# Local attention: minima of negated scores as the bias, q normalised with k, and a new order within a step

## The chip, the cores and the metric

The kernel runs on one core of one Trainium2 chip. The metric is the time of one execution on the device in microseconds, the median of several runs. TensorE (PE) does the matrix products and the transpositions, VectorE (DVE), ScalarE (ACT) and GpSimd (POOL) the elementwise work, SyncE (SP) issues most transfers. SBUF is the memory on the chip, PSUM the one that TensorE writes to.

## The reference, cut to what matters

A sequence of 4096 tokens of width 256 goes through a stack of two layers, a causal attention with 16 heads, and the same stack again. Every layer has a local attention and a gated MLP. The local attention is what the change touches; it runs four times (two layers, two calls). For 8 heads of width 64 and windows of 128 tokens it computes

```python
q = l2norm(q) * qs                     # per head; then k likewise
q, k = rotary_xpos(q, k)               # rotation, with a scale that grows along the sequence
sim = einsum('bhwid,bhwjd->bhwij', 8 * q, k)    # own window and the one before: 256 keys
sim = where(mask, -max, sim)           # causal, and not more than 128 back
out = einsum('bhwij,bhwjd->bhwid', softmax(sim), v)
x = x + out @ wo
```

The softmax subtracts the largest score of a row, takes exponentials and divides by their sum.

## The kernel before, in words

The tokens X stay in SBUF as 32 tiles of 128 tokens. `window_attention` walks over them, one tile a step, as a software pipeline: in the step of tile `cur`, TensorE makes the scores of `cur`, the output of the tile before (`prv`), the product with the q and k weights for the tile after the next (`nxt2`), and the product with the v weights for the next (`nxt`). Each engine has one `step` function, and the order of the lines in it is the order in which the engine works; semaphores hold the engines together. The helper `stepped` runs the first and the last steps written out and 28 of a stage in a loop, two steps to an iteration. The matrix product with the weights is split into high and low parts of the numbers, three products for one.

The order of a step, engine by engine:

- TensorE: turns q and k of `cur` (L210) and the shifted tokens `h` of `nxt2` (L219); turns the normalised probabilities of `prv` in four groups (L233); scores of `cur` (L247); probabilities by v (L260); q and k products (L195); output product of `prv` (L277); v product (L195 again). One PSUM ring of four banks takes the transposed tiles, the scores and the output product in turn. The first group of turned probabilities goes to the bank that held the output product of the step before, and so waits for `x_added` (L226); the fourth goes to the bank of the turned tokens and waits for `hT_split` (L230).
- ScalarE: copies q, k and h out of the ring (L301, L303, L306), then the turned probabilities (L310); the exponentials of `cur` with their row sums (L315), one instruction per head, the bias being `nbias` and the scale `rnorm`; squares of q and k for `nxt2` (L323).
- VectorE: the low part of hT (L342); eight instructions that add the mask to a head's scores and keep the row's maximum (L351); after every four of them `nbias`, minus the maximum times `rnorm` (L357); the copies of oT and v (L361, L365); reciprocals of the sums and the normalisation of the probabilities (L370, L373); the rotation of `nxt2`, whose products with cosines and sines go to `turned` (L383) and `crossed` (L387, L389); the output added into X (L393); the sum of squares `ssq` (L395).
- GpSimd: scales the rotation tables of the coming tile (L408); then for one tile the maximum of `ssq` with a small number (L421), the power -1/2 that makes `rnorm` (L425), `turned` plus `crossed` for k (L426) and for q (L429), and k by `rnorm` (L432). q isn't normalised here; its factor comes in as the scale of the exponentials.

At the end of a stage the last steps also prepare the MLP: statistics (L90), layer norm (L107), and on GpSimd the low parts of the MLP weights (L442, L445).

Of the kernel before, what the change touches and what calls it, by code (L numbers as in the profile page):

```python
# [10 lines left out]
ALU = mybir.AluOpType  # L11
# [28 lines left out]
NEG = -1e30  # L40
# [70 lines left out]
def window_attention(nc, m, sem, before):  # L111
# [3 lines left out]
    with ExitStack() as ctx:  # L115
# [24 lines left out]
        smax = sb("smax", [P, 2, WH])  # L140
        nbias = sb("nbias", [P, 2, WH])
# [49 lines left out]
        def _(pe):  # L191
# [7 lines left out]
            def step(pair, odd):  # L199
                cur, nxt, nxt2, prv = (tile_at(pair, before, odd, k) for k in (0, 1, 2, -1))  # L200
                is_cur, is_nxt, is_nxt2, is_prv = (exists(pair, odd, k) for k in (0, 1, 2, -1))
                is_prv2 = exists(pair, odd, -2)
                if is_cur:
# [8 lines left out]
                if is_nxt2:  # L212
                    pe.wait_ge(sem.h_in[nxt2.slot], 48 * nxt2.turn + 48)
                    if is_prv:
                        pe.wait_ge(sem.masked, WH * prv.count + 8)
                    elif is_nxt:
                        pe.wait_ge(sem.hT_split, nxt.count + 1)
                    for c in range(KC):
                        mm = nc.tensor.transpose(ring[:, HT, c * P:(c + 1) * P], h[:, nxt2.slot, c * P:(c + 1) * P], m.ident[:])  # L219
                    mm.then_inc(sem.hT_made, 1)  # L220
# [67 lines left out]
        def _(act):  # L288
            def step(pair, odd):
                cur, nxt, nxt2, prv = (tile_at(pair, before, odd, k) for k in (0, 1, 2, -1))  # L290
                is_cur, is_nxt, is_nxt2, is_prv = (exists(pair, odd, k) for k in (0, 1, 2, -1))
                if isinstance(pair, int) and 2 * pair + odd == NT - 1:
# [4 lines left out]
                    for chunks in W2_PIECES:  # L297
                        nc.scalar.copy(m.w2_parts[0][:, chunks], m.w2[:, chunks]).then_inc(sem.w2_high_made, 1)
                if is_cur:
# [4 lines left out]
                if is_nxt2:  # L304
                    act.wait_ge(sem.hT_made, nxt2.count + 1)
                    nc.scalar.copy(hT[0][:, nxt2.slot], ring[:, HT, 0:D].rearrange("p (c t) -> p c t", t=P)).then_inc(sem.hT_copied, 1)  # L306
# [23 lines left out]
        def _(dve):  # L330
            def step(pair, odd):
# [30 lines left out]
                if is_cur:  # L362
# [4 lines left out]
                    for half in range(2):  # L367
# [4 lines left out]
                        for head in range(k, k + 4):  # L372
                            nc.vector.tensor_scalar(probs[:, cur.slot, head], probs[:, cur.slot, head],  # L373
                                                    rsum[:, cur.slot, head:head + 1], None, ALU.mult).then_inc(sem.probs_normal, 1)
                if is_nxt2:
# [3 lines left out]
                    if is_nxt:  # L379
                        dve.wait_ge(sem.qk_rotated, nxt.count + 1)  # L380
                    raw = qkv_ps[:, 0:2].rearrange("p c (h d) -> p c h d", d=WD)
                    tab = rope[:, nxt2.slot].rearrange("p (c f) d -> p c f d", f=2)
# [1282 lines left out]
```

## Time and profile before

| | us |
|---|---|
| median of 3 runs | 5019.95 (5010.09 to 5020.31) |
| profiled execution | 5051.81 |
| its span | 5050.0 |
| PE busy | 4361.4 (86%) |
| DVE busy | 3809.5 (75%) |
| ACT busy | 2686.9 (53%) |
| POOL busy | 1232.7 (24%) |

The profile describes one execution, the one of 5051.81 us; its span runs from the first to the last instruction. An engine's busy share is over the whole span, in which the four stages of local attention, the four MLPs and the causal attention stand one after the other. In the rows, L351 is line 351 of the kernel, `out<-in` names what an instruction writes and reads, and the brackets say how long the engine sat idle before it and who released it. Where several equal instructions follow one another, a row of the timeline stands for all of them (x4) with the time from the first start to the last end; an instruction's time can overlap the start of the next, since the engines work as pipelines.

### The profile page before, as it was taken

How to read it: one execution, taken by the hardware profiler on the slowest of the kernel's cores; microseconds unless marked ns; L12 is line 12 of the kernel's file. 1: busy time of each engine (PE TensorE's matmuls, PEld its weight loads, DVE VectorE, ACT ScalarE, POOL GpSimd, SP SyncE). 2: the span in 40 equal slices, each digit the busy share in tenths (PEclk: the TensorE clock that was granted, in tenths of full speed). 3: DMA queues.
4: the chain of work that ended last, by engine and by line, in shares of the span. 5: the costliest groups of instructions: out<-in, count | busy, mean ns of one | idle time of the engine just before them, and what ended most of it. 6: DMA issues, size and time to landing. Idle time of an engine off the chain costs nothing. (4 is left out here: it accounts for less than half of the span.)

```text
span 5050.0 us, 100310 instructions
## 1 busy us (share of the span) xinstructions
PE 4361.4 (86%) x32256; PEld 2832.9 (56%) x32256; DVE 3809.5 (75%) x9274; ACT 2686.9 (53%) x5074; POOL 1232.7 (24%) x1285
## 2 busy tenths in 40 slices
PE   5888797888897499989989999997788889888887
PEld 4777686777674233333333333333577767677676
DVE  6888556888558688979878788894788855788855
ACT  5666334666333066757656566774466633566522
POOL 4454104445015100000000000003445400454400
PEclk9999899999999689989989898999899989999999
DMA  2001100001105322020220202001000110000012
GB/s 75 18 17 34 32 15 22 19 17 32 35 28 155 75 25 27 2 27 2 27 27 2 27 2 27 2 2 62 30 19 17 32 35 16 21 19 17 30 38 76
DMA packets 178541, 149.61 MB, mean 30 GB/s; under 512 B 22320, under 2 KB 173456, under 8 KB 176528
## 3 DMA queue, kind: packets, MB, share of 16 engines
q1 hardware_dynamic: 136144, 120.78, 10.3%
q10 hardware_dynamic: 42112, 25.17, 1.7%
q8 instruction: 162, 2.65, 0.2%
q14 instruction: 123, 1.01, 0.1%
HBM read 82.45 MB, written 29.88 MB: 22 GB/s over the span
## 5 line engine op out<-in xcount | busy, mean ns | idle before, releaser
L1223 ACT ACTIVATE d_probs<-d_st 128x1024 f32<-128x1024 f32 (+3 forms) x1152 | 1088.9, 956 | 584.5 <-PE d_st L1154 311.0
L1261 DVE TENSOR_REDUCE d_chunk_max<-d_s 128x1 f32<-128x512 f32 x1792 | 1150.8, 686 | 168.3 <-PE d_s L1123 146.7
L315 ACT ACTIVATE probs_s<-scores_s,nbias_s,rnorm_s 128x256 f32<-128x256 f32 x1024 | 601.0, 589 | 434.7 <-DVE nbias_s L357 434.5
L1178 PE MATMUL d_o<-d_probs,d_v 128*32 128x256 f32 (+1 forms) x8704 | 734.2, 404 | 4.7 <-ACT d_sums L1217 1.8
L1123 PE MATMUL d_s<-d_k,d_q 48*128 48x512 f32 (+3 forms) x2304 | 596.5, 514 | 143.9 <-DVE d_chunk_max L1261 67.0
L1123 PEld LDWEIGHTS d_s<-d_k,d_q 48*128 48x128 f32 x2304 | 230.1, 196 | 659.6 <-DVE d_chunk_max L1261 466.8
L351 DVE CUSTOM_DVE_ANT_0 scores_s<-ring_s,masks 128x256 f32<-128x256 f32 x1024 | 371.6, 417 | 264.3 <-PE ring_s L247 264.3
L1154 PE MATMUL d_st<-d_q,d_k 50*128 50x512 f32 (+3 forms) x2304 | 469.8, 403 | 17.9 <-issue 17.5
L233 PE MATMUL ring_s<-ident,probs_s 128*128 128x128 f32 x2048 | 263.7, 280 | 194.5 <-DVE tokens L393 181.0
L1304 POOL CAST d_max_parts<-d_neg_max 128x8 fp32r<-128x8 f32 x64 | 12.1, 189 | 1616.5 <-DVE d_neg_max L1266 1567.0
L425 POOL TENSOR_TENSOR rnorm_s<-ssq_s,minus_half 128x16 f32<-128x16 f32 x128 | 374.4, 2925 | 26.2 <-POOL ssq_s L421 25.6
L195 PE MATMUL qkv_ps_s<-wqkv_high_s,hT_high_s 128*128 128x512 f32 x768 | 348.0, 453 | 33.0 <-DVE hT_low_s L342 30.3
L1178 PEld LDWEIGHTS d_o<-d_probs,d_v 128*32 128x32 f32 x8704 | 176.7, 110 | 338.3 <-issue 217.5
L310 ACT COPY probsT_s<-ring_s 128x512 f32<-128x512 f32 x512 | 263.2, 600 | 192.9 <-PE ring_s L233 192.8
L566 ACT ACTIVATE gate_s<-ag_ps_s,b 128x512 f32<-128x512 f32 x192 | 132.1, 688 | 426.4 <-PE ag_ps_s L513 426.4
L233 PEld LDWEIGHTS ring_s<-ident,probs_s 128*128 128x128 f32 x2048 | 222.0, 142 | 236.7 <-issue 202.8
L513 PE MATMUL ag_ps_s<-mhT_high_s,w_high_s 128*128 128x512 f32 (+1 forms) x704 | 286.9, 408 | 46.7 <-DVE u_s L583 35.1
L583 DVE SCALAR_TENSOR_TENSOR u_s<-ag_ps_s,b,gate_s 128x512 f32<-128x512 f32 x192 | 143.8, 749 | 219.6 <-ACT gate_s L566 217.1
L195 PE MATMUL qkv_ps_s<-wqkv_high_s,hT_low_s 128*128 128x512 f32 x768 | 307.8, 401 | 0.0
L195 PE MATMUL qkv_ps_s<-wqkv_low_s,hT_high_s 128*128 128x512 f32 x768 | 307.6, 401 | 0.0
L277 PE MATMUL ring_s<-wo,oT_s 128*128 128x256 f32 x1024 | 264.9, 403 | 47.9 <-DVE oT_s L361 44.3
L373 DVE TENSOR_SCALAR probs_s<-probs_s,rsum_s 128x256 f32<-128x256 f32 x1024 | 293.3, 350 | 9.1
(144 smaller groups left out, 8600.5 us busy)
## 6 DMA issues: line engine op xcount, KB each, us to landing
rope_raw_s<-in_rope_dram SPq DMA_DIRECT2D x128, 128.0 KB, 3.4
parts_dram<-c_partsT ACTq DMA_DIRECT2D x32, 512.0 KB, 3.7
d_q<-parts_dram SPq DMA_DIRECT2D x42, 256.0 KB, 11.5
d_k<-parts_dram SPq DMA_DIRECT2D x42, 256.0 KB, 16.5
h_s<-tokens SPq DMA_DIRECT2D x128, 64.0 KB
mlp_h_s<-tokens SPq DMA_DIRECT2D x32, 256.0 KB
h_s<-tokens SPq DMA_DIRECT2D x128, 63.5 KB
mlp_h_s<-tokens SPq DMA_DIRECT2D x32, 254.0 KB
```

Of the source, the lines that this page charges most:

```text
L195: mm = nc.tensor.matmul(qkv_ps[:, j], hT[high_or_low[0]][:, slot, c], w[high_or_low[1]][:, c, j * INNER:(j + 1) * INNER], start=(n == 0), ...
L233: mm = nc.tensor.transpose(ring[:, PT[n], (2 * i + b) * P:(2 * i + b + 1) * P], probs[:, prv.slot, 2 * n + i, b * P:(b + 1) * P], m.ident[:])
L315: nc.scalar.activation(probs[:, cur.slot, head], scores[:, head], ACT.Exp, bias=nbias[:, cur.slot, head:head + 1], scale=rnorm[:, cur.slot ...
L351: nc.vector.tensor_tensor_reduce(out=scores[:, head], in0=ring[:, SC[n // 2][i], n % 2 * 2 * P:(n % 2 + 1) * 2 * P], in1=mask, scale=1.0, ...
L373: nc.vector.tensor_scalar(probs[:, cur.slot, head], probs[:, cur.slot, head], rsum[:, cur.slot, head:head + 1], None, ALU.mult).then_inc(s ...
L425: nc.gpsimd.tensor_tensor(rnorm[:, cur.slot], ssq[:, cur.slot], m.minus_half[:, 0:2 * WH], ALU.pow).then_inc(sem.rnorm_made, 1)
L513: mm = nc.tensor.matmul(ag_ps[0:rows, c % 2, half], w1[parts[0]][:, k, col:col + rows], hT_parts[parts[1]][:, k], start=(n == 0), stop=(n ...
L1123: nc.tensor.matmul(s_ps[:, (n + head) % BANKS, 0:w], q[rows(head, SROWS), b, t * P:(t + 1) * P], k[rows(head, SROWS), b, c * GW:c * GW + w ...
L1154: mm = nc.tensor.matmul(st[:, n % 2, head, col:GW], k[rows(head, MROWS), b, j * P:(j + 1) * P], q[rows(head, MROWS), b, g * GW + col:(g + ...
L1178: mm = nc.tensor.matmul(o_ps[32 * c:32 * c + 32, cols], vh[:, b, head, j0 + odd], probs[:, n % PROBS, head, cols], start=(j0 == 0 and half ...
L1223: nc.scalar.activation(probs[:, n % PROBS, :, col:GW], st[:, n % 2, :, col:GW], ACT.Exp).then_inc(exp_made, 1)
L1261: nc.vector.tensor_reduce(largest, s, AX.X, ALU.max).then_inc(s_read, 1)
```

## The change

The tables that rotate q carry the opposite sign, so TensorE makes negated scores, and the masks hold +1e30 (`FAR`) in place of -1e30. VectorE adds the mask and keeps the row's minimum, and ScalarE takes exp(-score + minimum): the minimum is the bias itself, and `nbias` is gone. This asks for scores with both factors in them, so GpSimd now multiplies q and k by `rnorm` in one instruction of 1024 elements, in place. Its order becomes: both additions, maximum, power, multiplication; VectorE's next rotation waits for the additions (`qk_joined`) and no longer for the multiplication. The sum of squares moves from the end of a step to the following step, behind the low part of hT. hT is turned and copied ahead of q and k. The addition into X stands between `turned` and `crossed`. ScalarE waits for each head's mask. In the causal stage, which reads one of the masks, a copy becomes a multiplication by -1.

The cuts below come in the order TensorE, ScalarE, VectorE, GpSimd, tables.

```diff
-                if is_cur:
-                    pe.wait_ge(sem.qk_rotated, cur.count + 1)
...
                 if is_nxt2:
                     pe.wait_ge(sem.h_in[nxt2.slot], 48 * nxt2.turn + 48)
...
+                if is_cur:
+                    pe.wait_ge(sem.qk_rotated, cur.count + 1)
...
                     for head in range(WH):
-                        if head % 4 == 0:
-                            act.wait_ge(sem.nbias_made, 2 * cur.count + head // 4 + 1)
+                        act.wait_ge(sem.masked, WH * cur.count + head + 1)
                         nc.scalar.activation(probs[:, cur.slot, head], scores[:, head], ACT.Exp,
-                                             bias=nbias[:, cur.slot, head:head + 1], scale=rnorm[:, cur.slot, head:head + 1],
+                                             bias=lowest[:, cur.slot, head:head + 1], scale=-1.0,
...
+                if is_nxt:
+                    dve.wait_ge(sem.squared, 2 * nxt.count + 2)
+                    nc.vector.tensor_reduce(ssq[:, nxt.slot], squares[:].rearrange("p c (h d) -> p (c h) d", d=WD), AX.X, ALU.add).then_inc(sem.ssq_made, 1)
...
-                                                       scale=1.0, scalar=-3e38, op0=ALU.add, op1=ALU.max,
-                                                       accum_out=smax[:, cur.slot, head:head + 1]).then_inc(sem.masked, 1)
-                        if head % 4 == 3:
-                            k = 4 * (head // 4)
-                            dve.wait_ge(sem.masked, WH * cur.count + head + 1)
-                            nc.vector.scalar_tensor_tensor(out=nbias[:, cur.slot, k:k + 4], in0=smax[:, cur.slot, k:k + 4], scalar=-1.0,
-                                                           in1=rnorm[:, cur.slot, k:k + 4], op0=ALU.mult, op1=ALU.mult).then_inc(sem.nbias_made, 1)
+                                                       scale=1.0, scalar=3e38, op0=ALU.add, op1=ALU.min,
+                                                       accum_out=lowest[:, cur.slot, head:head + 1]).then_inc(sem.masked, 1)
...
                     if is_nxt:
-                        dve.wait_ge(sem.qk_rotated, nxt.count + 1)
+                        dve.wait_ge(sem.qk_joined, nxt.count + 1)
                     nc.vector.tensor_tensor(turned...)
+                if is_prv:
+                    dve.wait_ge(sem.out_made, prv.count + 1)
+                    nc.vector.tensor_tensor(X[:, prv.place], X[:, prv.place], ring[:, OUT, 0:D], ALU.add).then_inc(sem.x_added, 1)
+                if is_nxt2:
                     nc.vector.tensor_tensor(cr[...])
-                if is_prv:
-                    dve.wait_ge(sem.out_made, prv.count + 1)
-                    nc.vector.tensor_tensor(X[:, prv.place], X[:, prv.place], ring[:, OUT, 0:D], ALU.add).then_inc(sem.x_added, 1)
-                if is_nxt2:
-                    nc.vector.tensor_reduce(ssq[:, nxt2.slot], ...)
...
+                pass_gate(pool, sem, sem.qk_read, cur.count + 1)
+                if exists(pair, odd, -1):
+                    pool.wait_ge(sem.qkT_made, 2 * last.count + 2)
+                nc.gpsimd.tensor_tensor(qk[:, 1], turned[:, 1], crossed[:, 1], ALU.add)
+                nc.gpsimd.tensor_tensor(qk[:, 0], turned[:, 0], crossed[:, 0], ALU.add).then_inc(sem.qk_joined, 1)
                 pass_gate(pool, sem, sem.ssq_made, cur.count + 1)
                 nc.gpsimd.tensor_scalar(ssq[:, cur.slot], ssq[:, cur.slot], 1e-24, None, ALU.max).then_inc(sem.ssq_kept, 1)
                 pool.wait_ge(sem.ssq_kept, cur.count + 1)
-                if exists(pair, odd, -2):
-                    pool.wait_ge(sem.probs_made, WH * last2.count + WH)
                 nc.gpsimd.tensor_tensor(rnorm[:, cur.slot], ssq[:, cur.slot], m.minus_half[:, 0:2 * WH], ALU.pow).then_inc(sem.rnorm_made, 1)
-                nc.gpsimd.tensor_tensor(turned[:, 1], turned[:, 1], crossed[:, 1], ALU.add).then_inc(sem.k_turned, 1)
...
-                nc.gpsimd.tensor_tensor(qk[:, 0], turned[:, 0], crossed[:, 0], ALU.add)
                 pool.wait_ge(sem.rnorm_made, cur.count + 1)
-                pool.wait_ge(sem.k_turned, cur.count + 1)
-                nc.gpsimd.tensor_tensor(qk[:, 1]..., turned[:, 1]..., rnorm[:, cur.slot, WH:2 * WH]..., ALU.mult).then_inc(sem.qk_rotated, 1)
+                pool.wait_ge(sem.qk_joined, cur.count + 1)
+                nc.gpsimd.tensor_tensor(qk[:]..., qk[:]..., rnorm[:, cur.slot]..., ALU.mult).then_inc(sem.qk_rotated, 1)
...
-    tables = np.stack([8.0 * cos * scale, 8.0 * sin * scale, cos / scale, sin / scale], 1)
+    tables = np.stack([-8.0 * cos * scale, -8.0 * sin * scale, cos / scale, sin / scale], 1)
```

## Rows read from the trace of the kernel before

**Rows 1.** Table by stretch, first attention stage: start, end, length, busy by engine (instructions), clock.
```profile
100.00:500.00 400.00, 357.45 (x2698) 290.17 (x2698) 338.94 (x972) 246.48 (x675) 198.22 (x161) 1.00 0.08 23
```

**Rows 2.** Source view of L393, 80 to 502 us: ns min/median/max, first and last start.
```profile
L393 DVE TENSOR_TENSOR tokens<-tokens,ring_s x29: 404/409/416, 85.9 to 501.4; 128x256 f32 x28, 128x256 f32<-128x256 f32 x1
```

**Rows 3.** Timeline of VectorE, one step: start us, length us, instruction, idle before.
```profile
308.44 0.41 DVE L393 TENSOR_TENSOR tokens<-tokens,ring_s 128x256 f32 x1
308.76 1.21 DVE L395 TENSOR_REDUCE ssq_s<-squares_s 128x16 f32<-128x1024 f32 x1
...
312.29 0.42 DVE L351 CUSTOM_DVE_ANT_0 scores_s<-ring_s,masks 128x256 f32<-128x256 f32 x1 [1.98 <-PE ring_s L247]
...
313.79 1.08 DVE L357 SCALAR_TENSOR_TENSOR nbias_s<-smax_s,rnorm_s 128x4 f32<-128x4 f32 x1
...
317.05 0.68 DVE L361 COPY oT_s<-o_ps_s 128x512 f32<-128x512 f32 x1
...
318.44 1.14 DVE L373 TENSOR_SCALAR probs_s<-probs_s,rsum_s 128x256 f32<-128x256 f32 x4
319.73 0.18 DVE L370 RECIPROCAL rsum_s<-psum_row_s 128x4 f32<-128x4 f32 x1
319.94 1.14 DVE L373 TENSOR_SCALAR probs_s<-probs_s,rsum_s 128x256 f32<-128x256 f32 x4
321.00 1.22 DVE L383 TENSOR_TENSOR turned_s<-qkv_ps_s,rope_s 128x1024 f32<-128x1024 f32 x1
322.14 0.68 DVE L387 TENSOR_TENSOR crossed_s<-qkv_ps_s,rope_s 128x512 f32<-128x512 f32 x1
...
323.33 0.41 DVE L393 TENSOR_TENSOR tokens<-tokens,ring_s 128x256 f32 x1
```

**Rows 4.** Timeline of TensorE in the same step.
```profile
308.99 2.03 PE L233 MATMUL ring_s<-ident,probs_s 128*128 128x128 f32 x16 [1.54 <-DVE tokens L393]
...
312.88 1.97 PE L260 MATMUL o_ps_s<-probsT_s,v_s 128*64 128x128 f32 x32
...
317.40 0.39 PE L195 MATMUL qkv_ps_s<-wqkv_high_s,hT_low_s 128*128 128x512 f32 x1
317.86 1.99 PE L277 MATMUL ring_s<-wo,oT_s 128*128 128x256 f32 x8
```

**Rows 5.** Source view of L357, all stages.
```profile
L357 DVE SCALAR_TENSOR_TENSOR nbias_s<-smax_s,rnorm_s x256: 161/855/6341, 61.1 to 4787.8; 128x4 f32<-128x4 f32 x128
```

**Rows 6.** Timeline of GpSimd in the same step as rows 3.
```profile
310.17 0.25 POOL L421 TENSOR_SCALAR ssq_s<-ssq_s 128x16 f32<-128x16 f32 x1 [7.25 <-DVE ssq_s L395]
310.68 2.93 POOL L425 TENSOR_TENSOR rnorm_s<-ssq_s,minus_half 128x16 f32<-128x16 f32 x1 [0.26 <-POOL ssq_s L421]
313.58 1.28 POOL L426 TENSOR_TENSOR turned_s<-turned_s,crossed_s 128x512 f32<-128x512 f32 x1
...
316.06 1.04 POOL L432 TENSOR_TENSOR qk_s<-turned_s,rnorm_s 128x512 f32<-128x512 f32 x1
317.06 0.74 POOL L408 TENSOR_TENSOR rope_s<-rope_raw_s,scales 128x256 f32<-128x256 f32 x1
```

**Rows 7.** Source view of L315, the exponentials, all stages.
```profile
L315 ACT ACTIVATE probs_s<-scores_s,nbias_s,rnorm_s x1024: 583/587/605, 61.7 to 4790.5; 128x256 f32<-128x256 f32 x171
```

**Rows 8.** Source view of L373, the normalisation, 3584 to 3600 us.
```profile
L373 DVE TENSOR_SCALAR probs_s<-probs_s,rsum_s x9: 340/349/825, 3584.9 to 3600.0; 128x256 f32<-128x256 f32 x9
```

**Rows 9.** Timeline of GpSimd early in the third stage.
```profile
3584.10 1.05 POOL L432 TENSOR_TENSOR qk_s<-turned_s,rnorm_s 128x512 f32<-128x512 f32 x1
3585.10 0.80 POOL L408 TENSOR_TENSOR rope_s<-rope_raw_s,scales 128x256 f32<-128x256 f32 x1
```

**Rows 10.** Timelines at the end of the first stage, VectorE and GpSimd.
```profile
521.53 6.19 DVE L357 SCALAR_TENSOR_TENSOR nbias_s<-smax_s,rnorm_s 128x4 f32<-128x4 f32 x1
...
517.60 6.58 POOL L442 TENSOR_TENSOR w_low_s<-w_s,w_high_s 128x693 fp32r<-128x693 f32 x4
```

**Rows 11.** Timeline of VectorE at the start of the first stage.
```profile
53.39 1.23 DVE L383 TENSOR_TENSOR turned_s<-qkv_ps_s,rope_s 128x1024 f32<-128x1024 f32 x1 [6.77 <-POOL qk_s L432]
```

More of the change, by code:

```diff
@@ L39 @@
 GW = GT * P
-NEG = -1e30
+NEG, FAR = -1e30, 1e30
 EPS = 1e-5
@@ L139, in window_attention @@
         scores = sb("scores", [P, WH, 2 * P])
-        smax = sb("smax", [P, 2, WH])
-        nbias = sb("nbias", [P, 2, WH])
+        lowest = sb("lowest", [P, 2, WH])
         probs = sb("probs", [P, 2, WH, 2 * P])
@@ L202, in step @@
                 is_prv2 = exists(pair, odd, -2)
-                if is_cur:
-                    pe.wait_ge(sem.qk_rotated, cur.count + 1)
-                    for c, slot in ((0, QT), (1, KT)):
-                        if is_prv:
-                            pe.wait_ge(sem.masked, WH * prv.count + 4 + 3 * c)
-                        for j in range(WH // 2):
-                            mm = nc.tensor.transpose(ring[:, slot, j * P:(j + 1) * P], qk[:, c, j * P:(j + 1) * P], m.ident[:])
-                        mm.then_inc(sem.qkT_made, 1)
                 if is_nxt2:
@@ L220, in step @@
                     mm.then_inc(sem.hT_made, 1)
+                if is_cur:
+                    pe.wait_ge(sem.qk_rotated, cur.count + 1)
+                    for c, slot in ((0, QT), (1, KT)):
+                        if is_prv:
+                            pe.wait_ge(sem.masked, WH * prv.count + 4 + 3 * c)
+                        for j in range(WH // 2):
+                            mm = nc.tensor.transpose(ring[:, slot, j * P:(j + 1) * P], qk[:, c, j * P:(j + 1) * P], m.ident[:])
+                        mm.then_inc(sem.qkT_made, 1)
                 if is_prv:
@@ L298, in step @@
                         nc.scalar.copy(m.w2_parts[0][:, chunks], m.w2[:, chunks]).then_inc(sem.w2_high_made, 1)
+                if is_nxt2:
+                    act.wait_ge(sem.hT_made, nxt2.count + 1)
+                    nc.scalar.copy(hT[0][:, nxt2.slot], ring[:, HT, 0:D].rearrange("p (c t) -> p c t", t=P)).then_inc(sem.hT_copied, 1)
                 if is_cur:
@@ L374, in step @@
                                                     rsum[:, cur.slot, head:head + 1], None, ALU.mult).then_inc(sem.probs_normal, 1)
+                raw = qkv_ps[:, 0:2].rearrange("p c (h d) -> p c h d", d=WD)
+                tab = rope[:, nxt2.slot].rearrange("p (c f) d -> p c f d", f=2)
                 if is_nxt2:
@@ L390, in step @@
                                             tab[:, :, 1, H:WD].unsqueeze(2).broadcast_to([P, 2, WH, H]), ALU.mult).then_inc(sem.qk_read, 1)
-                if is_prv:
-                    dve.wait_ge(sem.out_made, prv.count + 1)
-                    nc.vector.tensor_tensor(X[:, prv.place], X[:, prv.place], ring[:, OUT, 0:D], ALU.add).then_inc(sem.x_added, 1)
-                if is_nxt2:
-                    nc.vector.tensor_reduce(ssq[:, nxt2.slot], squares[:].rearrange("p c (h d) -> p (c h) d", d=WD), AX.X, ALU.add).then_inc(sem.ssq_made, 1)
             for n, (c, cols) in enumerate(W_PIECES):
@@ L410, in step @@
             def step(pair, odd):
-                cur, last, last2 = (tile_at(pair, before, odd, -k) for k in (0, 1, 2))
+                cur, last = (tile_at(pair, before, odd, -k) for k in (0, 1))
                 if exists(pair, odd, 1):
@@ L1281, in _ @@
             nc.vector.memset(past[:, 0:GW - P], 0.0).then_inc(past_set, 1)
-            nc.vector.tensor_copy(past[:, GW - P:GW], m.masks[:, 0, 0:P]).then_inc(past_set, 1)
+            nc.vector.tensor_scalar(past[:, GW - P:GW], m.masks[:, 0, 0:P], -1.0, None, ALU.mult).then_inc(past_set, 1)
             dve.wait_ge(past_set, 2)
@@ L1462 @@
 ATTENTION_SEMS = """h_in:2 rope_in:2 w_attn_in rope_made hT_made hT_copied qkT_made qkT_copied pT_made pT_copied
-    scores_made masked nbias_made probs_made rsum_made probs_normal o_summed oT_copied out_made x_added
-    qk_made v_made v_copied squared qk_read ssq_made ssq_kept rnorm_made k_turned qk_rotated window_cleared
+    scores_made masked probs_made rsum_made probs_normal o_summed oT_copied out_made x_added
+    qk_made v_made v_copied squared qk_read ssq_made ssq_kept rnorm_made qk_joined qk_rotated window_cleared
     w1_high_made mhT_high_made mhT_split
@@ L1477, in window_masks @@
     i, j = np.arange(P)[:, None], np.arange(P)[None, :]
-    own = np.where(j > i, NEG, 0.0)
-    past = np.where(j < i, NEG, 0.0)
+    own = np.where(j > i, FAR, 0.0)
+    past = np.where(j < i, FAR, 0.0)
     even, odd = np.concatenate([own, past], 1), np.concatenate([past, own], 1)
-    first = np.concatenate([own, np.full((P, P), NEG)], 1)
+    first = np.concatenate([own, np.full((P, P), FAR)], 1)
     return np.stack([even, odd, first], 1).astype(np.float32)
```

12 lines of the change are left out of this document (4 added, 8 removed).

## The prediction

> **What bounds the kernel now.** First the stage table: in a stretch of the first attention stage TensorE, VectorE, ScalarE and GpSimd are busy 357, 339, 246 and 198 of 400 us, at a granted clock of 1.00 (2.4 GHz) [rows 1]. No engine is full, so a loop of waits sets the pace. The additions into X say how much is at stake: the first 29 of a stage start from 85.9 to 501.4 us, 28 intervals of 14.84 [rows 2]; the step that I read is 14.89 long (308.44 to 323.33 [rows 3]). There are four such stages; all else of the kernel I leave as it is.
>
> Then the timelines of VectorE and TensorE over one step. The addition into X starts at 308.44; TensorE, which had sat idle 1.54 us for it, starts turning the probabilities at 308.99 [rows 3, 4]. The scores come 3.30 us later, and VectorE, idle 1.98 us for them, starts its masks at 312.29. From there it runs without a gap to the next X at 323.33 [rows 3]. So the loop is X, probabilities turned, scores, masks, `nbias`, the two copies, normalisation, rotation, X. It is VectorE's 11.04 us from mask to X, and 3.85 us through TensorE.
>
> Why `nbias` is so dear stands in the source view: on 4 elements it takes 161 ns at least, 855 in the median, 6341 at most [rows 5]. The GpSimd timeline explains it: the `nbias` of 313.79 ends at 314.87, just as the addition that GpSimd began at 313.58 ends (314.86) [rows 3, 6]. An instruction with two operands in SBUF waits for the running GpSimd instruction. The masks ran beside the power (310.68 to 313.61) with no stretching.
>
> **The change, part by part.**
>
> *Bias from the minima.* Both `nbias` instructions and their waits go. Eight masks need 8 x 0.345 = 2.76 us; 312.29 to 317.05 is 4.76 [rows 3]. Off the loop: 2.00 us. The trace shows only an add-and-maximum; I take add-and-minimum at the same price, with a bound above in the slower rival. The exponentials no longer wait for four heads and the bias: they start some 2.5 us sooner and, at 587 ns each in the median [rows 7], end about 5.3 us after the first mask. The second half's normalisation is VectorE's turn at 2.76 + 1.39 + 1.50 (318.44 to 319.94) = 5.65 us, so ScalarE is not late next. The copy of `oT` needs the sums that TensorE ends at 314.85, 2.56 us after the first mask [rows 4]: no wait either.
>
> *X amid the rotation.* The two `crossed` instructions, 1.19 us (322.14 to 323.33), go behind X: 1.19 us off the loop [rows 3]. `qk_read` comes 0.33 us later against X's old place; its takers have slack.
>
> *Sum of squares behind `hT_low`.* From behind X it goes to the next step, where VectorE has had 1.98 us idle. Behind X now stand `crossed` 1.19, `hT_low` and the sum 1.55 together: 3.07 with X's 0.33, under the 3.85 until the scores. Hidden, with 0.8 us to spare. A fourth transposition of probabilities asks for `hT_low` 1.5 us after the first; it is done about then.
>
> *hT first.* TensorE and ScalarE do the same work in another order; the q and k copies come 0.3 us later, needed by the second and third group of transpositions 0.5 and 1.0 us on. Cost nothing; with the cover gone at most 0.3 us a step.
>
> *GpSimd.* The two additions come first, then maximum, power, and one multiplication of 1024 elements in place of 512. VectorE's rotation now waits for the additions alone: never late in steady state.
>
> The VectorE loop without stalls: 0.55 (X to transposition) + 3.30 + 2.76 + 1.39 (copies, reciprocal: 317.05 to 318.44) + 2.56 (normalisation) + 1.14 (`turned`) = 11.70 us. TensorE's own work does not shrink: 14.89 less the 1.54 idle and 0.23 before the output product (the product before it starts at 317.40, spaced 0.23; the output product at 317.86 [rows 4]) is 13.12. By these two the period would be 13.12.
>
> **What I think is late next.** Normalisation has one large operand, but it too waits for GpSimd: in the first 16 us shown of the third stage nine of them take 349 ns in the median and 825 at most [rows 8]. The 825 is among the four that begin at 3584.9, beside a table scaling that ran 3585.10 to 3585.90 [rows 9]. In the old order GpSimd was done (317.80) before the first normalisation (318.44) [rows 3, 6]. In the new one, from X at 0: X 0.33, `crossed` 1.19, start of GpSimd 0.20 (the sum's end 309.97 to 310.17), two additions 2 x 1.24 (313.58 to 316.06), maximum to power 0.51, power 2.90, so the multiplication starts at 7.6. Its length is an estimate: 512 elements take 1.04 and 16 take 0.25 (the maximum), so 1024 take some 1.8; between 1.6 (at the slope from the table scaling, 256 in 0.74, to 512) and 2.3 (at the additions' pace, 1.28 for 512). It ends at 9.4, table scaling 0.74 later at 10.15 [rows 6]. Normalisation is ready at 0.55 + 3.30 + 2.76 + 1.39 = 8.0: inside the multiplication. One slips through between it and the table scaling; seven and a reciprocal follow, 7 x 0.264 (1.14 for four, the last 0.349 long) + 0.21 (319.73 to 319.94 [rows 3]) = 2.06, then `turned` 1.14. X to X: 0.33 + 1.19 + 0.20 + 2.48 + 0.51 + 2.90 + 1.80 + 0.74 + 2.06 + 1.14 = 13.35 us, above both 13.12 and 11.70. The ends: 13.12 (no stall) and 13.9 (the long multiplication).
>
> The Trainium skill, "SBUF — State Buffer", section "Who interferes with whom", has the rule behind this: the vector engine's tensor_scalar in its two-port mode and any instruction with two SBUF inputs share a port pair with GpSimd; who comes second waits for the whole instruction. By it 13.35; if it did not bear on the normalisation, 13.12. The 825 ns agrees with it. The same section says that a tensor_reduce never contends on trn2, which would cost the moved sum nothing; no row here has it beside a running GpSimd instruction.
>
> **The ends of a stage.** In the last full step `nbias` hangs 6.19 us (521.53 to 527.72) behind GpSimd's splitting of the MLP weights, which had begun at 517.60 [rows 10]. Without it the exponentials start at once, but the normalisations meet the splits until 527.7. From there some 1.5 us of them remain; before, it was eight exponentials of 0.587 [rows 7] and the last four normalisations, 6.0 us: 4.5 won. One short step before it wins about 1. At the start the second tile's rotation waited 6.77 us until 53.39 for the rotated k [rows 11]; now only for the additions, so the first scores come some 3 us sooner and the next step 2 more. Sum 10.5 a stage, between 5 and 14.
>
> **Sum.** (14.84 - 13.35) x 28 = 41.7; with 10.5 it is 52.2 a stage, 209 in four. The profiled execution took 5051.8 us (span 5050.0), 31.9 above the median of the runs, 5019.95; I take the saving over unchanged: 4843 profiled, 4811 as the median. The turned sign of tables and masks is made before the launch; the one instruction that turns it back for the causal stage replaces a copy.
>
> **Rivals.**
> 1. *TensorE is the bound.* Normalisation gets by GpSimd, or the multiplication is shorter: 13.12. For it: the 13.35 is 0.23 above, and the first normalisation there began at 3584.9, beside a multiplication that ran to 3585.15 [rows 9], and one of the four took only 340. Against: the 825. (14.84 - 13.12) x 28 = 48.2, with 10.5 a stage 235: 4785.
> 2. *The sum of squares is blocked too.* It would start at 1.93 beside the additions (1.72 to 4.20) and end at 5.3 in place of 3.1; the maximum waits for it, 1.3 us on the loop: 14.7, little gained but the ends, 30 to 60 us: 4975. For it: it reads SBUF alone, as `nbias`; against: one input, and no row shows it stretched (but none has it beside GpSimd).
> 3. *Slower: the minimum is not a single pass.* The loop without masks is 11.70 - 2.76 = 8.94; it passes 14.84 from 0.74 us a head. At three passes (1.03) the period is 17.2: 2.3 x 28 x 4 = 263, less 42 at the ends: 5240. For it: no row shows the minimum; against: the custom instruction takes the maximum in one pass at 0.345.
>
> **Chances.** Forecast (13.2 to 13.9) 0.58; rival 1 0.25; rival 2 0.08, of which 0.03 with nothing left; slower 0.06; 0.03 for a gain near 1% of other make. A change of under 0.2%, 10 us, cannot be told from none: faster 0.91, same 0.03, slower 0.06. The range takes in rival 1 with good ends and the long multiplication with poor ones: 4765 to 4890.
>
> **What would show it.** No `nbias`; X 13.1 to 13.9 us apart; TensorE's idle before the turning of probabilities 0.5 or less; the first normalisations of a step at 0.6 us or more, ending with GpSimd's multiplication or table scaling; masks still 0.345 apart; the sum of squares still 1.21. If normalisations stay at 349 ns, the period is TensorE's. If the sum of squares is stretched or masks take more than 0.42, the prediction is wrong.

## The result, and the profile after

The changed kernel takes 4816.68 us in the median of four runs (4803.36 to 4831.49), against 5017.28 (5010.09 to 5020.31) of the kernel before in four: a ratio of 0.9595, 95% interval 0.9569 to 0.9621. The forecast was 4811, in the range 4765 to 4890. The profiled execution took 4806.92 us, with a span of 4805.0.

**The pace.** In the source view, X is written from 79.4 us on, and the start of the 29th of the first stage is at 452.49: 28 intervals of 13.325 us, against 14.84 [rows 2]. The other three stages have 13.326, 13.334 and 13.326. The forecast was 13.35. The table by stretch, with the columns of rows 1, has TensorE at 377 us of 400 (357 before):

```profile
100.00:500.00 400.00, 377.08 (x2865) 312.79 (x2864) 358.94 (x979) 250.23 (x717) 238.01 (x174) 0.99 0.09 28
```

**One step.** VectorE's timeline, to be laid beside rows 3:

```profile
306.19 0.41 DVE L383 TENSOR_TENSOR tokens<-tokens,ring_s 128x256 f32 x1
306.51 0.69 DVE L387 TENSOR_TENSOR crossed_s<-qkv_ps_s,rope_s 128x512 f32<-128x512 f32 x1
...
308.05 1.21 DVE L344 TENSOR_REDUCE ssq_s<-squares_s 128x16 f32<-128x1024 f32 x1
310.11 0.42 DVE L352 CUSTOM_DVE_ANT_0 scores_s<-ring_s,masks 128x256 f32<-128x256 f32 x1 [0.85 <-PE ring_s L246]
...
312.87 0.69 DVE L357 COPY oT_s<-o_ps_s 128x512 f32<-128x512 f32 x1
...
314.27 3.01 DVE L369 TENSOR_SCALAR probs_s<-probs_s,rsum_s 128x256 f32<-128x256 f32 x4
317.21 0.17 DVE L366 RECIPROCAL rsum_s<-psum_row_s 128x4 f32<-128x4 f32 x1
317.41 1.14 DVE L369 TENSOR_SCALAR probs_s<-probs_s,rsum_s 128x256 f32<-128x256 f32 x4
318.47 1.22 DVE L379 TENSOR_TENSOR turned_s<-qkv_ps_s,rope_s 128x1024 f32<-128x1024 f32 x1
319.60 0.41 DVE L383 TENSOR_TENSOR tokens<-tokens,ring_s 128x256 f32 x1
```

GpSimd's timeline of the same step, beside rows 6:

```profile
308.15 1.28 POOL L418 TENSOR_TENSOR qk_s<-turned_s,crossed_s 128x512 f32<-128x512 f32 x1 [4.96 <-DVE crossed_s L389]
309.38 1.28 POOL L419 TENSOR_TENSOR qk_s<-turned_s,crossed_s 128x512 f32<-128x512 f32 x1
310.62 0.26 POOL L421 TENSOR_SCALAR ssq_s<-ssq_s 128x16 f32<-128x16 f32 x1
310.96 2.93 POOL L423 TENSOR_TENSOR rnorm_s<-ssq_s,minus_half 128x16 f32<-128x16 f32 x1
313.97 1.90 POOL L426 TENSOR_TENSOR qk_s<-qk_s,rnorm_s 128x1024 f32<-128x1024 f32 x1
315.83 0.78 POOL L403 TENSOR_TENSOR rope_s<-rope_raw_s,scales 128x256 f32<-128x256 f32 x1
```

The reader is to see three things. Eight masks go from 310.11 to 312.87, 0.345 apart, with nothing between them: `nbias` is gone. The first four normalisations, 1.14 when free, take 3.01: they start 0.30 us behind the start of GpSimd's multiplication. Taken one by one, the first ends 0.15 us behind the multiplication (315.87) and the second 0.16 behind the table scaling (316.61):

```profile
314.27 1.75 DVE L369 TENSOR_SCALAR probs_s<-probs_s,rsum_s 128x256 f32<-128x256 f32 x1
315.95 0.82 DVE L369 TENSOR_SCALAR probs_s<-probs_s,rsum_s 128x256 f32<-128x256 f32 x1
```

And `turned` follows 1.86 us behind the end of the table scaling (315.83 + 0.78 = 316.61). So the loop runs through both engines: X, `crossed`, GpSimd's six instructions, the normalisations held up by the last two, `turned`, X. TensorE waits for X 0.20 and 0.34 us, in place of 1.54 [rows 4]:

```profile
306.74 2.10 PE L232 MATMUL ring_s<-ident,probs_s 128*128 128x128 f32 x16 [0.20 <-DVE tokens L383]
...
320.15 2.10 PE L232 MATMUL ring_s<-ident,probs_s 128*128 128x128 f32 x16 [0.34 <-DVE tokens L383]
```

**The end of a stage.** The splits of the MLP weights, which held `nbias` [rows 10], now hold the normalisations: the first four take 6.54 us. Below are the first of them, the splits on GpSimd, and TensorE:

```profile
472.44 5.75 DVE L369 TENSOR_SCALAR probs_s<-probs_s,rsum_s 128x256 f32<-128x256 f32 x1
...
467.90 6.63 POOL L436 TENSOR_TENSOR w_low_s<-w_s,w_high_s 128x693 fp32r<-128x693 f32 x4
474.44 3.61 POOL L439 TENSOR_TENSOR w_low_s<-w_s,w_high_s 128x768 fp32r<-128x768 f32 x2
...
480.72 3.65 PE L232 MATMUL ring_s<-ident,probs_s 128*128 128x128 f32 x16 [6.88 <-DVE tokens L383]
```

This one normalisation does not get in at the end of the split that runs when it starts. It waits through all that are left, to 478.05. In the step above one got in behind each GpSimd instruction; what makes the difference was not tested.

The last three intervals between the X of a stage are 11.68, 15.99 and 9.68 us in the first; before they were 12.64, 19.83 and 8.44. The first two are 4.8 shorter, and the last is 1.2 longer. In it stand 16 transpositions at 3.65 us, after TensorE sat idle 6.88; the granted clock from 480.6 to 484.5 is 0.50 (1.2 GHz):

```profile
480.60:484.50 3.90, 3.65 (x16) 3.27 (x16) 1.27 (x4) 1.85 (x4) 0.00 (x0) 0.50 0.02 4
```

Before, the half clock (0.50 from 529.9 to 533.8) followed an idle time of 7.40 us and fell on the output product ahead of it, inside the middle interval. There it was hidden, since VectorE came to its X at 533.84 from the normalisations without a gap:

```profile
530.03 3.78 PE L277 MATMUL ring_s<-wo,oT_s 128*128 128x256 f32 x8 [7.40 <-DVE oT_s L361]
```

### The profile page after: what moved, and what is told of

It reads as the page before. It is cut to its first block and busy times, and to the rows that moved or that the text cites. A ratio compares the mean times of both kernels' runs of the same rounds, so it can differ in the third digit from the quotient of the medians.

```text
span 4805.0 us, 101026 instructions
## 1 busy us (share of the span) xinstructions
PE 4309.2 (90%) x32256; PEld 2838.3 (59%) x32256; DVE 3772.4 (79%) x9018; ACT 2617.9 (54%) x5074; POOL 1350.2 (28%) x1285
## 5 line engine op out<-in xcount | busy, mean ns | idle before, releaser
L1172 PE MATMUL d_o<-d_probs,d_v 128*32 128x256 f32 (+1 forms) x8704 | 720.1, 398 | 4.7 <-ACT d_sums L1211 1.8
L1117 PE MATMUL d_s<-d_k,d_q 48*128 48x512 f32 (+3 forms) x2304 | 586.8, 506 | 145.1 <-DVE d_chunk_max L1255 69.0
L313 ACT ACTIVATE probs_s<-scores_s,lowest_s 128x256 f32<-128x256 f32 x1024 | 506.2, 495 | 146.1 <-DVE lowest_s L352 146.1
L369 DVE TENSOR_SCALAR probs_s<-probs_s,rsum_s 128x256 f32<-128x256 f32 x1024 | 523.8, 573 | 9.0
L418 POOL TENSOR_TENSOR qk_s<-turned_s,crossed_s 128x512 f32<-128x512 f32 x128 | 163.3, 1276 | 615.8 <-DVE crossed_s L389 596.4
L232 PE MATMUL ring_s<-ident,probs_s 128*128 128x128 f32 x2048 | 273.7, 283 | 64.0 <-DVE tokens L383 54.4
```

Source lines behind the costliest of these rows:

```text
L232: mm = nc.tensor.transpose(ring[:, PT[n], (2 * i + b) * P:(2 * i + b + 1) * P], probs[:, prv.slot, 2 * n + i, b * P:(b + 1) * P], m.ident[:])
L1117: nc.tensor.matmul(s_ps[:, (n + head) % BANKS, 0:w], q[rows(head, SROWS), b, t * P:(t + 1) * P], k[rows(head, SROWS), b, c * GW:c * GW + w ...
L1172: mm = nc.tensor.matmul(o_ps[32 * c:32 * c + 32, cols], vh[:, b, head, j0 + odd], probs[:, n % PROBS, head, cols], start=(j0 == 0 and half ...
```

## The experiments

The theory, which the expectations call the port loop: the changed kernel's loop goes through GpSimd's multiplication and table scaling, because a normalisation waits for the running GpSimd instruction. Against it: TensorE's own work, and a count by instructions in which VectorE's order sets the pace whatever GpSimd does. The pace is the sharper measure; single times of one kernel spread by up to 53 us (4985.78 to 5039.05, the kernel before beside one set of runs). It is the mean of 28 intervals between the starts of X, the four stages agreeing within 0.03 us.

| kernel | us a step | median us | ratio to before, 95% |
|---|---|---|---|
| before | 14.84 | 5017.28 | |
| after | 13.33 | 4816.68 | 0.9595 (0.9569 to 0.9621) |
| two multiplications | 15.02 | 5027.77, one run | |
| tables late | 12.88 | 4759.52 | 0.9473 (0.9424 to 0.9521) |
| X last | 13.12 | 4794.36 | 0.9553 (0.9503 to 0.9603) |
| bias alone | 13.15 | 4799.94 | 0.957 (0.9519 to 0.9621) |
| one-port normalisation | 12.88 | 4736.84 | 0.9447 (0.9393 to 0.95) |
| bias back | 13.33 | 4808.96, one run | |
| order alone | 13.88 | 4897.25 | 0.978 (0.972 to 0.9839) |
| sum back | 13.34 | 4848.36, one run | |
| one port, two multiplications | 12.88 | 4747.16, one run | |
| one port, no moves | 13.76 | 4869.72 | 0.9671 (0.9611 to 0.9731) |
| scale from a column | 13.33 | 4845.44, one run | |

All but "order alone" are edits of the changed kernel.

**Two multiplications.** GpSimd's multiplication once more, its product unused.

```diff
+                nc.gpsimd.tensor_tensor(spare[...], qk[...], rnorm[...], ALU.mult)
                 nc.gpsimd.tensor_tensor(qk[...], qk[...], rnorm[...], ALU.mult).then_inc(sem.qk_rotated, 1)
```

> The kernel after, with a second multiplication of the same 1024 elements on GpSimd, into a spare tile, ahead of the one that is used. Port loop (from X over crossed, the additions, power, multiplication and tables on GpSimd to the normalisations that they hold up, and over turned back to X): the 1.86 us come on top, X to X 13.33 becomes 15.2 and the four normalisations of the first half take 4.8 in place of 2.9. TensorE as the bound: GpSimd's product is ready 1 us before TensorE asks for it in the kernel after, so at most 0.9 is added, and with the normalisations unharmed X to X stays between 13.3 and 14.2.

13.33 became 15.02: 1.69 us for 1.86 added (304.08 to 305.94 in its trace). GpSimd still sat idle 4.69 us before a step's first addition, so its own queue was not full; the first four normalisations took 4.54 us. One more of them gets in, between the two multiplications, so that five are left behind the table scaling in place of six: about 0.26 us less than the sum that was expected. The loop goes through GpSimd.

**Tables late.** The table scaling waits for the eighth normalisation.

```diff
+                if exists(pair, odd, ahead - 3):
+                    pool.wait_ge(sem.probs_normal, WH * (a.count - 3) + WH)
                 nc.gpsimd.tensor_tensor(rope[:, a.slot], rope_raw[:, a.slot], m.scales[:], ALU.mult)...
```

> The kernel after, with GpSimd's table scaling held back until the normalisations of the step are done; it is not needed before the rotation of the next step. Port loop: its 0.75 us leave the loop, which would be 12.6; TensorE's own 13.12 decides, X to X 13.1 to 13.2, 15 to 25 us off the whole. TensorE already the bound in the kernel after: X to X stays 13.33 and the time the same.

The pace is 12.88, below what was expected, as TensorE's floor is lower than worked out. Its timeline has a step of 12.87 (311.33 to 324.20) with no wait in it:

```profile
311.33 0.38 PE L209 MATMUL ring_s<-ident,h_s 128*128 128x128 f32 x2
311.55 1.04 PE L218 MATMUL ring_s<-ident,qk_s 128*128 128x128 f32 x8
312.42 1.99 PE L232 MATMUL ring_s<-ident,probs_s 128*128 128x128 f32 x16
...
324.20 0.38 PE L209 MATMUL ring_s<-ident,h_s 128*128 128x128 f32 x2
```

**X last.** X goes back behind `crossed`.

```diff
-                if is_prv:
-                    dve.wait_ge(sem.out_made, prv.count + 1)
-                    nc.vector.tensor_tensor(X[:, prv.place], ...)
                 if is_nxt2:
                     nc.vector.tensor_tensor(cr[...])
+                if is_prv:
+                    dve.wait_ge(sem.out_made, prv.count + 1)
+                    nc.vector.tensor_tensor(X[:, prv.place], ...)
```

> The kernel after, with the addition into X back behind crossed. Port loop: crossed, and with it GpSimd, starts 0.33 us sooner, the loop without X is 13.0, and TensorE's 13.12 decides: X to X 13.1 to 13.2, 15 to 25 us less. The count of the prediction, by which the new place takes 1.19 off the loop: X to X 14.5, some 130 us more.

13.12, as expected: 0.21 less, where a count by VectorE's order had 14.5. `crossed` is ahead of GpSimd in the port loop; X ahead of `crossed` only puts its own 0.33 into it. The move costs something here.

The expected number came for another reason, by luck: TensorE's own work is 12.88, not 13.12, and TensorE still waits for X. GpSimd's first addition no longer waits for `crossed`, but until TensorE has turned the q and k of the tile before, which lie where it writes; so in all 29 steps from 80 to 450 us:

```profile
317.95 1.94 PE L232 MATMUL ring_s<-ident,probs_s 128*128 128x128 f32 x16 [0.24 <-DVE tokens L390]
...
317.79 1.28 POOL L418 TENSOR_TENSOR qk_s<-turned_s,crossed_s 128x512 f32<-128x512 f32 x1 [4.57 <-PE ring_s L218]
```

So the loop takes in TensorE's step as well as the held normalisations. This is read from the trace; no run tests it by itself.

**Bias alone.** X, the sum of squares and hT all go back to their old places; the minima, the multiplication of q with k and GpSimd's order stay.

```diff
-                if is_nxt:
-                    dve.wait_ge(sem.squared, 2 * nxt.count + 2)
-                    nc.vector.tensor_reduce(ssq[:, nxt.slot], ...)
...
+                if is_nxt2:
+                    nc.vector.tensor_reduce(ssq[:, nxt2.slot], ...)
```

Shown is the sum of squares; X moves as in "X last", and hT goes behind q and k on TensorE and ScalarE.

> The kernel after, with the three moves undone: X behind crossed, the sum of squares behind X, q and k turned ahead of hT. Only the bias from the minima and GpSimd's new order and wider multiplication remain. Port loop: as with X alone put back, X to X 13.1 to 13.2, as fast as the kernel after or 15 to 25 us faster, so the moves earn nothing. If each move earns what stands in its place in VectorE's order: X to X 14.3 to 14.6, 110 to 140 us slower than the kernel after.

13.15, as expected in the number; here too GpSimd's additions wait for TensorE's turning of q and k (27 of 28 steps). Without any of the moves a step is 0.17 us shorter than with them; between the two medians the runs show no difference (the intervals overlap). The place of hT was not undone by itself.

**One-port normalisation.** The normalisation also sums what it writes, into a column that nobody reads.

```diff
                             nc.vector.tensor_scalar(probs[:, cur.slot, head], probs[:, cur.slot, head],
-                                                    rsum[:, cur.slot, head:head + 1], None, ALU.mult)...
+                                                    rsum[:, cur.slot, head:head + 1], 0.0, ALU.mult, ALU.add,
+                                                    accum_out=unused[:, cur.slot, head:head + 1])...
```

> The kernel after, with the normalisation in the form that also writes a sum of its output (into a tile that nothing reads). The Trainium skill, SBUF - State Buffer, Who interferes with whom, says that this form of tensor_scalar does not enter the two-port mode. Port loop, with that rule: the normalisations no longer wait for GpSimd, four of the first half take 1.3 to 1.5 us in place of 2.9, the loop through GpSimd is cut, and TensorE decides with 12.9 as in the run with late tables: 45 to 65 us less than the kernel after. If the wait has another cause (a limit on what the two engines read at once, or the reads of the sums): the four still take 2.9 and X to X stays 13.3 or more.

VectorE's timeline, and GpSimd's multiplication beside it:

```profile
304.46 0.48 DVE L370 TENSOR_SCALAR_CACHE_REDUCE probs_s<-probs_s,rsum_s 128x256 f32<-128x256 f32 x1
...
304.87 0.47 DVE L370 TENSOR_SCALAR_CACHE_REDUCE probs_s<-probs_s,rsum_s 128x256 f32<-128x256 f32 x1
...
303.93 1.91 POOL L428 TENSOR_TENSOR qk_s<-qk_s,rnorm_s 128x1024 f32<-128x1024 f32 x1
```

They start 0.40 apart from 304.46 on, while the multiplication runs until 305.84: none is held. Nor is any in the whole run, by the source view (ns, least, median and most):

```profile
L370 DVE TENSOR_SCALAR_CACHE_REDUCE probs_s<-probs_s,rsum_s x1024: 473/476/482, 60.4 to 4461.1; 128x256 f32<-128x256 f32 x171
```

Each is dearer by 0.14 (0.40 against 0.264), and yet the pace falls to TensorE's 12.88. The ends win too. The last three intervals sum to 31.7 us in place of 37.2 to 38.5, since the splits no longer hold the normalisations; TensorE's idle before the last probabilities is 2.58 us, and they are turned in 1.94. This is the fastest version of the study. The Trainium skill, "SBUF — State Buffer", section "Who interferes with whom", excepts from the two-port modes the form of tensor_scalar that also writes out its accumulator; these rows agree.

**Bias back.** An instruction on four elements with two operands in SBUF, as `nbias` was, after every four masks; nobody waits for it.

```diff
+                        if head % 4 == 3:
+                            dve.wait_ge(sem.masked, WH * cur.count + head + 1)
+                            nc.vector.scalar_tensor_tensor(out=unused[:, k:k + 4], in0=lowest[:, cur.slot, k:k + 4], scalar=-1.0,
+                                                           in1=m.minus_half[:, k:k + 4], op0=ALU.mult, op1=ALU.mult)
```

> The kernel after, with an unused instruction of the old nbias's kind (4 elements, two operands in SBUF) after every four masks. Port loop: the first of them comes 5.4 us behind X, while GpSimd's power runs (4.8 to 7.7 behind X); if the power holds the port for its whole length, both together push the normalisation about 1 us past the end of the tables, X to X 14.3 to 14.8; if it does not, they cost 0.3 us each and hide, X to X 13.3 to 13.5. The prediction's count, 2.0 us off the loop for the two: X to X 15.3.

13.33: it costs nothing. Its first stands amid GpSimd's power, and the second too, 312.68 to 315.61 (VectorE, then GpSimd):

```profile
313.32 0.16 DVE L359 SCALAR_TENSOR_TENSOR unused_s<-lowest_s,minus_half 128x4 f32<-128x4 f32 x1
...
314.99 0.16 DVE L359 SCALAR_TENSOR_TENSOR unused_s<-lowest_s,minus_half 128x4 f32<-128x4 f32 x1
...
312.68 2.93 POOL L429 TENSOR_TENSOR rnorm_s<-ssq_s,minus_half 128x16 f32<-128x16 f32 x1
```

The power held up neither of the two; an addition held up `nbias` (1.08 in rows 3). What delays `nbias` is which GpSimd instruction stands beside it. In the new order the masks and the bias meet the power.

**Order alone.** The kernel before with the three moves; bias, GpSimd's order and q's scale as before. (No diff is shown: it is the change without its bias and GpSimd parts.)

> The kernel before, with the moves alone: X between turned and crossed, the sum of squares behind the low part of hT, hT ahead of q and k. The bias, the exponentials and GpSimd's order are those of before. Port loop: GpSimd now starts 3.3 us behind X, its power ends at 6.7, its products and tables at 10.9; the two nbias wait to 6.7 and 9.2, the normalisation to 10.9, X to X 14.2 to 14.4, 40 to 80 us less than the kernel before. The prediction's count, 1.19 us off the loop: X to X 13.65, 130 us less.

13.88, between the 13.65 of VectorE's count and the 14.2 to 14.4 of the port loop. Its VectorE and GpSimd show why:

```profile
310.32 0.16 DVE L360 SCALAR_TENSOR_TENSOR nbias_s<-smax_s,rnorm_s 128x4 f32<-128x4 f32 x1
312.07 0.71 DVE L360 SCALAR_TENSOR_TENSOR nbias_s<-smax_s,rnorm_s 128x4 f32<-128x4 f32 x1
...
314.11 2.34 DVE L376 TENSOR_SCALAR probs_s<-probs_s,rsum_s 128x256 f32<-128x256 f32 x4
...
308.58 2.92 POOL L427 TENSOR_TENSOR rnorm_s<-ssq_s,minus_half 128x16 f32<-128x16 f32 x1 [0.17 <-POOL ssq_s L423]
...
311.47 1.30 POOL L428 TENSOR_TENSOR turned_s<-turned_s,crossed_s 128x512 f32<-128x512 f32 x1
```

The first `nbias` passes beside the power (0.16), the second is held by the addition (0.71), and the normalisations take 2.34 beside the multiplication and the table scaling. So with the old GpSimd order, too, the loop goes through GpSimd. The expectation let the power hold the first `nbias`, and so came out too long: the time is 122 us less than before (5019.72 to 4897.25 among the runs of this set), nearer to the 130 of VectorE's count than to the port loop's 40 to 80.

**Sum back.** The sum of squares goes behind `crossed`, before `hT_low`.

```diff
-                if is_nxt:
-                    dve.wait_ge(sem.squared, 2 * nxt.count + 2)
-                    nc.vector.tensor_reduce(ssq[:, nxt.slot], ...)
...
                     nc.vector.tensor_tensor(cr[...]).then_inc(sem.qk_read, 1)
+                    nc.vector.tensor_reduce(ssq[:, nxt2.slot], ...)
```

> The kernel after, with the sum of squares back behind crossed, ahead of the low part of hT. Port loop: the sum is ready long before GpSimd's additions end, so the loop stays; the low part of hT comes 1.1 us later, TensorE waits up to 1.1 us for it at the fourth group of transposed probabilities and takes that from the wait for X: X to X 13.3 to 13.5. If each move earns what it takes out of VectorE's order ahead of the scores: X to X 14.0 to 14.5.

13.34: no gain from its place. The wait only changes. TensorE no longer waits for X, but for `hT_low` at the fourth group:

```profile
323.01 1.55 PE L232 MATMUL ring_s<-ident,probs_s 128*128 128x128 f32 x12
324.95 0.66 PE L232 MATMUL ring_s<-ident,probs_s 128*128 128x128 f32 x4 [0.39 <-DVE hT_low_s L340]
```

**One port, two multiplications.** Both edits of those names together.

> The one-port normalisation, with the second multiplication on GpSimd added as in the first run. Port loop cut: the 1.86 us have 1.4 us or more to spare before TensorE asks for q and k, X to X stays 12.88 to 12.95, against the 1.69 us that the same addition cost the kernel after. If GpSimd's length bounds the step in another way than through the normalisation: X to X 14.5.

12.88. The same added multiplication that cost 1.69 costs nothing here. Both multiplications run beside the normalisations (307.57 to 311.07), and no normalisation of the run is stretched:

```profile
L371 DVE TENSOR_SCALAR_CACHE_REDUCE probs_s<-probs_s,rsum_s x1024: 473/476/482, 63.4 to 4488.3; 128x256 f32<-128x256 f32 x171
...
307.04 1.91 POOL L429 TENSOR_TENSOR spare_s<-qk_s,rnorm_s 128x1024 bf16<-128x1024 f32 x1
308.90 1.90 POOL L431 TENSOR_TENSOR qk_s<-qk_s,rnorm_s 128x1024 f32<-128x1024 f32 x1
```

Of all tests this one is the closest to the theory: GpSimd's length reaches the loop through the held normalisations and by no other way.

**One port, no moves.** One-port normalisation on "bias alone".

> The one-port normalisation, with the three moves undone. Without the stall VectorE's own order is the next loop: in the run with the moves, mask to X is 8.72 us (300.30 to 309.02), to which come 0.55 and 3.30 through TensorE, 12.57, just under TensorE's 12.88. With crossed ahead of X again 1.19 more: X to X 13.75, some 95 us slower than with the moves. If the moves earn nothing whatever bounds the step: 12.9 and the same time.

13.76, as expected (the medians, from two sets of runs, lie 133 us apart where 95 was expected; 28 steps in four stages make 99 of it). TensorE waits 0.75 us a step for X:

```profile
304.91 2.03 PE L233 MATMUL ring_s<-ident,probs_s 128*128 128x128 f32 x16 [0.75 <-DVE tokens L389]
```

Without the hold-up VectorE's own order binds, and the moves are worth 13.76 - 12.88 = 0.88 us a step; with it they cost 0.17.

**Scale from a column.** The exponentials take their -1 from a column in SBUF.

```diff
-                                             bias=lowest[:, cur.slot, head:head + 1], scale=-1.0,
+                                             bias=lowest[:, cur.slot, head:head + 1], scale=minus_one[:, head:head + 1],
```

> The kernel after, with the exponentials' scale taken from a column of -1 in SBUF in place of the constant. If the column makes the difference between 589 ns before and 495 after: 580 to 595 again; if it is something else in the change (the wait for each head, the operands' place): 495. X to X 13.33 in both.

The exponentials are back at 589 ns, by the groups of this kernel; those of the changed kernel have 495:

```profile
L314 ACT ACTIVATE probs_s<-scores_s,lowest_s,minus_one_s 128x256 f32<-128x256 f32 x1024 | 601.0, 589 | 146.5 <-DVE lowest_s L353 146.5
```

```profile
L313 ACT ACTIVATE probs_s<-scores_s,lowest_s 128x256 f32<-128x256 f32 x1024 | 506.2, 495 | 146.1 <-DVE lowest_s L352 146.1
```

The pace stays 13.33: ScalarE is off the path. The Trainium skill, "ScalarE: Activation LUTs", section "What ACT_TABLE_LOAD costs", prices each operand of the activate that comes from a per-partition column at some 93 ns; the 94 here agree.

## Why the prediction was right, step by step

- *The port loop* was right, and each term can be read off the step above. Predicted and measured, from X to X: X 0.33 and 0.32 (306.19 to 306.51); `crossed` and the start of GpSimd 1.39 and 1.64 (to 308.15); two additions 2.48 and 2.47 (to 310.62); maximum to power 0.51 and 0.34 (to 310.96); power 2.90 and 3.01 (to 313.97); multiplication 1.80 and 1.86 (to 315.83); table scaling 0.74 and 0.78 (to 316.61); the rest of the normalisations 2.06 and 1.86 (to 318.47); `turned` 1.14 and 1.13 (to 319.60). In all 13.35 against 13.41 in this step and 13.33 in the mean. The path is right; that the sum came so close is in part luck, since single terms miss by up to 0.25 either way. In the rest of the normalisations the step that failed is "one slips through": two are through by the end of the table scaling, and six follow, not seven.
- *The floor of TensorE* was mis-sized: 13.12 predicted, 12.88 measured where nothing waits ("tables late"). The step that failed is "14.89 less the 1.54 idle and 0.23". Idle time counts from the end of the last product, but the next one starts before that end: in "tables late" the probabilities start at 312.42, while q and k run until 312.59. This is 0.17 of the 0.24. The rest is about what the output product adds: the product behind it starts 1.63 after it in the step of before (317.86 to 319.49), and 1.54 in "tables late" (321.09 to 322.63). It didn't touch the sum, but the first rival would have come out some 27 us faster (0.24 x 28 x 4). The first normalisation of 3584.9, which the prediction counted for that rival, was held too: it lasts 0.41 us and ends 0.15 behind the multiplication. In the third rival, 2.3 x 28 x 4 is 258 and not 263; nothing rests on it.
- *"Off the loop: 2.00 us" and "1.19 us off the loop"* were read from the old loop, and the prediction took care to add up the new one by itself. By the runs, neither shortens the new loop: an instruction of the old form costs nothing there ("bias back", in which the exponentials don't wait for it), and X amid the rotation costs 0.21 ("X last"). The part with bias and GpSimd alone gives 14.84 - 13.15 = 1.69 a step, the moves alone 14.84 - 13.88 = 0.96, both together 1.51. They don't add up, since either way the loop through GpSimd is what remains. By its trace the kernel before went through GpSimd already: its second `nbias`, below, ends at 317.13, as the multiplication of k does (316.06 + 1.04 = 317.10 [rows 6]), and the copies follow; no run tests this by itself. How much of the 1.69 is the bias and how much GpSimd's new order was not separated.

```profile
316.29 0.84 DVE L357 SCALAR_TENSOR_TENSOR nbias_s<-smax_s,rnorm_s 128x4 f32<-128x4 f32 x1
```

- *ScalarE is not late next*, *the sum of squares is hidden*, *masks at the same price*: all right. The sum takes 1.21 beside the addition of 308.15 to 309.43, so the second rival is out; the masks stay at 0.345, so the slower one is out too. The exponentials were priced at 587 and take 495; this was not foreseen, and moved nothing.
- *The ends*: 10.5 a stage predicted. The paces of the four stages are together 6.05 us shorter, which by 28 steps is 169. The last three intervals win 3.6, 2.6, 2.5 and 4.1. The step "4.5 won" and "about 1" was right in its place (3.8 and 1.0 in the first stage) but took no account of the half clock after TensorE's idle, which gives back 1.2 in the first stage, and 2.6 in the second (8.82 to 11.38). The start was under-sized: the first X of the kernel comes 6.5 us sooner (85.91 to 79.39) in place of 5, and from the last X of a stage to the first of the next it is 7.9 and 8.7 us less across the first and the third MLP. From the last X on, the kernel is 1.3 longer. With some 7.5 for the third stage's start, an estimate between the other three, 12.8 + 6.5 + 7.9 + 7.5 + 8.7 - 1.3 = 42: the sum of four times 10.5, though split otherwise, so that the sum agrees by luck.
- *From profile to median.* 169 + 42 is 211 by the two traces, predicted 209; the medians differ by 200.6 (190 to 216 by the interval of the ratio). The two spans differ by 245. The 34 beyond are in the causal stage: from the last X ahead of it to the first behind it 2322.4 us before and 2281.4 after, of which the start of the third stage can take some 7.5. That isn't shown to be the change: over the kernels of the table that share the changed one's causal stage, the same stretch takes from 2276.1 to 2318.4, and "order alone", which has the causal stage of before, takes 2287.9. What moves it wasn't tested; the granted clock in the table by stretch is 0.91 (1300 to 3580 us, before) and 0.92 (1195 to 3440, after).

## What to carry to other kernels

An instruction that waits for another engine's port can bring that engine's whole work into the loop, as here, though neither engine is full: look for instructions that take several times their usual length and lay the other engine's timeline beside them. The cheaper remedy may be a form of the instruction that needs no shared port, at a higher price of its own: 0.40 in place of 0.264 us bought 0.45 us a step here. And what a move is worth depends on which loop binds: the same three moves cost 0.17 us a step with the hold-up and earned 0.88 without it.

## What the runs showed of the hardware that was not expected

- GpSimd's power on 16 elements lasts 2.93 us, and an instruction of VectorE with two operands in SBUF takes its usual 0.16 beside it; beside an addition of 512 elements it took 1.08 [rows 3] and 0.71. So the power does not hold VectorE up for its whole length; whether it does for a part was not measured. The Trainium skill, "SBUF — State Buffer", section "Who interferes with whom", as the prediction tells it, has the second comer wait for the whole instruction; the power differs from it, and the measurement decides.
- A held instruction can wait longer than for the one GpSimd instruction that runs: a normalisation waited 5.75 us through the ends of three splits (472.44 to 478.20), as `nbias` did before for 6.19 [rows 10].
- A scale from a column costs 94 ns on an exponential of 256 elements (589 against 495).
- After TensorE was idle for 6.88 us (first stage) and 6.31 us (second stage) the granted clock was 0.50, and the 16 transpositions took 3.65 both times; after 2.58 us of idle in "one-port normalisation" they took 1.94, at 1.00.
